# GpSimd normalises the second token tile, and a constant product supplies eps for the denominators

## The edit

DVE makes `xhat` of tile 0 only, in the normalisation behind the convolutions and in that of each attention layer. `xhat` of tile 1 is made by POOL, behind its own two powers, and the transpose of tile 1 waits for POOL. DVE's k of tile 1 now waits for the power itself. `kmh_eps` is gone: the product with 0.21 takes `kmh`, and a further product of constants (`c21` by `eps_z`, 64 columns, of which the first half is zero), issued once a layer, starts the sum in the small bank and puts the 1e-6 there. The product that averages k now adds to that bank.

```diff
-def norm_steps(before=(), ends=("apply",), order=abreast):
+def norm_steps(before=(), ends=("apply",), order=abreast, own=T):
...
-        kmh_eps = sb("kmh_eps", [P, HEADS])
+        eps_z = sb("eps_z", [P, 2 * T * HEADS])
...
             for t in range(T):
-                norm_apply(dve, steps, src, dst, power, t)
+                if t < own:
+                    norm_apply(dve, steps, src, dst, power, t)
                 if then:
                     then(t)
...
+        def second_xhat(pool, steps):
+
+            pool.wait_ge(steps.sem, steps.after("rstd", T - 1))
+            nc.gpsimd.tensor_scalar(xhat[:, 1, :], sum_t[:, 1, :], mv[:, 0, 1:2], rs[:, 1:2], ALU.subtract, ALU.mult).then_inc(steps.sem, 1)
...
             for t in range(T):
-                pe.wait_ge(vec.sem, vec.after(f"{name}{t}"))
+                if t == 1 and second:
+                    pe.wait_ge(second.sem, second.after("xhat1"))
+                else:
+                    pe.wait_ge(vec.sem, vec.after(f"{name}{t}"))
...
+            def eps_first():
+
+                pe.wait_ge(set_pool.sem, set_pool.after("eps_z"))
+                nc.tensor.matmul(small_bank[:, 0:2 * T * HEADS], c21[:], eps_z[:], start=True, stop=True)
...
+                if i == 0:
+                    eps_first()
...
-                    mm = nc.tensor.matmul(kmean, kg[:, t, :], mean_of[:, 0:1], start=(t == 0), stop=(t == T - 1))
+                    mm = nc.tensor.matmul(kmean, kg[:, t, :], mean_of[:, 0:1], start=False, stop=True, skip_group_check=True)
...
-                pe.wait_ge(vec.sem, vec.after("kmh_eps"))
-                nc.tensor.matmul(den.rearrange("p (t h) -> p t h", t=T), c21[:], kmh_eps[:].unsqueeze(1).to_broadcast([P, T, HEADS]),
-                                 start=True, stop=False)
+                pe.wait_ge(vec.sem, vec.after("kmh"))
+                nc.tensor.matmul(den.rearrange("p (t h) -> p t h", t=T), c21[:], kmh[:].unsqueeze(1).to_broadcast([P, T, HEADS]),
+                                 start=False, stop=False, skip_group_check=True)
...
                     early_kv(i + 1, m, act, vec, lambda: kv_biases(i + 2))
+                    eps_first()
...
-                turn(pe, m, xhat, turn_bank, vec, warm=q_bank[0])
+                turn(pe, m, xhat, turn_bank, vec, warm=q_bank[0], second=pool)
...
                     dve.wait_ge(pe.sem, pe.after("kv", t))
+                    power = att_pool[i - 1] if i else conv_pool
+                    dve.wait_ge(power.sem, power.after("rstd", t))
                     scaled(i, m, t, 0)
...
-                for dst, plus in ((kmh, "head21"), (kmh_eps, "head21_eps")):
-                    nc.vector.scalar_tensor_tensor(out=dst[:], in0=late[:, LATE["head"]], scalar=kmean, in1=late[:, LATE[plus]],
-                                                   op0=ALU.mult, op1=ALU.add).then_inc(m.sem, 1)
+                nc.vector.scalar_tensor_tensor(out=kmh[:], in0=late[:, LATE["head"]], scalar=kmean, in1=late[:, LATE["head21"]],
+                                               op0=ALU.mult, op1=ALU.add).then_inc(m.sem, 1)
...
             norm_power(pool, conv_pool, conv_vec)
+            second_xhat(pool, conv_pool)
...
                 norm_power(pool, m, att_vec[i])
+                second_xhat(pool, m)
```

More of the change, by code:

```diff
@@ L73 @@
             ("h1_s", FC), ("h2_s", FC), ("gain", L + 1), ("shift", L + 1), ("bq", L), ("swap", P), ("head", HEADS),
-            ("head21", HEADS), ("head21_eps", HEADS), ("headmask", D), ("cos_t", T * D), ("sin_t", T * D), ("cosF", N), ("sinF", N),
+            ("head21", HEADS), ("headmask", D), ("cos_t", T * D), ("sin_t", T * D), ("cosF", N), ("sinF", N),
             ("ln2_g", D), ("ln2_b", D), ("w3_s", D), ("f_gain", D), ("f_shift", D), ("f_b2", D))
@@ L107, in staggered @@
     return sorted(((n, t) for n in names for t in range(T)), key=lambda x: names.index(x[0]) + 1.5 * x[1])
-def norm_steps(before=(), ends=("apply",), order=abreast):
-    return [(f"{n}{t}", 1) for n, t in order((*before, "stats", "aggr"))] + [(f"{n}{t}", 1) for t in range(T) for n in ends]
+def norm_steps(before=(), ends=("apply",), order=abreast, own=T):
+    return [(f"{n}{t}", 1) for n, t in order((*before, "stats", "aggr"))] + [(f"{n}{t}", 1) for t in range(T) for n in ends
+                                                                            if n != "apply" or t < own]
 def handed_pe(i):
@@ L268, in build @@
         set_pool = Steps(sem("set_pool"), *[(name, 1) for name in ("mean_of", "half", "eps0", "eps1", "eps2", "eps3", "eps4", "eps5", "ones", "pads", "x2pad", "warm",
-                                                                   "c21", "centred")])
+                                                                   "c21", "zero_k", "eps_z", "centred")])
         q_scaled, q_biased = sem("q_scaled"), sem("q_biased")
@@ L295, in build @@
         conv_vec = Steps(sem("conv_vec"), ("tap1", TAPS), ("q_bias", 1), ("tap2", len(VEC2)), ("both", 1),
-                         *norm_steps(before=("sum",), ends=("apply", "k"), order=staggered))
-        conv_pool = Steps(sem("conv_pool"), ("tap1", TAPS - 1), ("tap2", len(pool2) - 1), ("rstd", T))
+                         *norm_steps(before=("sum",), ends=("apply", "k"), order=staggered, own=1))
+        conv_pool = Steps(sem("conv_pool"), ("tap1", TAPS - 1), ("tap2", len(pool2) - 1), ("rstd", T), ("xhat1", 1))
         att_pe = [Steps(sem(f"att_pe{i}"), ("q0", 1), ("kmean", 1), ("q1", 1), ("kvm", 1), ("den", 1), ("o0", 1), ("h_t0", 1), ("o1", 1),
@@ L301, in build @@
                          *handed_act(i + 1)) for i in range(L)]
-        att_vec = [Steps(sem(f"att_vec{i}"), ("turned0", 2), ("v0", 1), ("v1", 1), ("turned1", 2), ("kmh", 1), ("kmh_eps", 1),
-                         ("q0", 2), ("kvm", 1), ("q1", 2), ("z", 1), *norm_steps(before=("oz", "sum"), order=staggered,
+        att_vec = [Steps(sem(f"att_vec{i}"), ("turned0", 2), ("v0", 1), ("v1", 1), ("turned1", 2), ("kmh", 1),
+                         ("q0", 2), ("kvm", 1), ("q1", 2), ("z", 1), *norm_steps(before=("oz", "sum"), order=staggered, own=1,
                                                            ends=("apply", "k") if i + 1 < L else ("apply",))) for i in range(L)]
-        att_pool = [Steps(sem(f"att_pool{i}"), ("kr0", 1), ("rstd", T)) for i in range(L)]
+        att_pool = [Steps(sem(f"att_pool{i}"), ("kr0", 1), ("rstd", T), ("xhat1", 1)) for i in range(L)]
         ffn_pe = Steps(sem("ffn_pe"), ("up", T * FC), ("down", T), ("T", T))
@@ L343, in norm_apply, with normalise @@
             nc.vector.tensor_scalar(dst[:, t, :], src[t], mv[:, 0, t:t + 1], rs[:, t:t + 1], ALU.subtract, ALU.mult).then_inc(steps.sem, 1)
-        def normalise(dve, steps, src, dst, eps, power, before=(), ready=None, then=None, order=abreast):
+        def normalise(dve, steps, src, dst, eps, power, before=(), ready=None, then=None, order=abreast, own=T):
             parts = (*before, *norm_parts(dve, steps, src, eps, ready).values())
@@ L360, in norm_power, with turn @@
                 nc.gpsimd.tensor_tensor(rs[:, t:t + n], mv[:, 1, t:t + n], minus_half[:, 0:n], ALU.pow).then_inc(steps.sem, 1)
-        def turn(pe, steps, src, dst, vec, name="apply", warm=None):
+        def second_xhat(pool, steps):
+            pool.wait_ge(steps.sem, steps.after("rstd", T - 1))
+            nc.gpsimd.tensor_scalar(xhat[:, 1, :], sum_t[:, 1, :], mv[:, 0, 1:2], rs[:, 1:2], ALU.subtract, ALU.mult).then_inc(steps.sem, 1)
+        def turn(pe, steps, src, dst, vec, name="apply", warm=None, second=None):
             for t in range(T):
-                pe.wait_ge(vec.sem, vec.after(f"{name}{t}"))
+                if t == 1 and second:
+                    pe.wait_ge(second.sem, second.after("xhat1"))
+                else:
+                    pe.wait_ge(vec.sem, vec.after(f"{name}{t}"))
                 nc.tensor.transpose(dst[t][:, tile(t)], src[:, t, :], ident).then_inc(steps.sem, 1)
@@ L633, in _ @@
             early_kv(0, conv_pe, conv_act, conv_vec)
-            turn(pe, conv_pe, xhat, turn_bank, conv_vec, warm=conv_bank[0])
+            turn(pe, conv_pe, xhat, turn_bank, conv_vec, warm=conv_bank[0], second=conv_pool)
+            def eps_first():
+                pe.wait_ge(set_pool.sem, set_pool.after("eps_z"))
+                nc.tensor.matmul(small_bank[:, 0:2 * T * HEADS], c21[:], eps_z[:], start=True, stop=True)
             pe.wait_ge(att_got, 16)
@@ L659, in _ @@
                 nc.tensor.matmul(kvm_bank[:, 0:D], ks[:, 1, :], kv_p[:, 1, D:2 * D], start=False, stop=True).then_inc(m.sem, 1)
-                pe.wait_ge(set_pool.sem, set_pool.after("c21"))
-                pe.wait_ge(vec.sem, vec.after("kmh_eps"))
-                nc.tensor.matmul(den.rearrange("p (t h) -> p t h", t=T), c21[:], kmh_eps[:].unsqueeze(1).to_broadcast([P, T, HEADS]),
-                                 start=True, stop=False)
+                pe.wait_ge(vec.sem, vec.after("kmh"))
```

(16 more changed lines are left out.)

## The program it belongs to

```python
def linear_attention(x, Wq, bq, Wk, bk, Wv, bv, g, bb):      # called L = 4 times, 16 heads of 8
    q = gelu(x @ Wq + bq) + 0.21
    k = gelu(x @ Wk + bk) + 0.21
    v = x @ Wv + bv
    q_r, k_r = rope(q), rope(k)
    ...
    kmean = jnp.mean(k, axis=2, keepdims=True)
    z = 1.0 / (jnp.einsum('bhnd,bhmd->bhnm', q, kmean) + 1e-06)
    kv = jnp.einsum('bhnd,bhne->bhde', k_r, v) / n
    out = jnp.einsum('bhnd,bhde->bhne', q_r, kv) * z
    ...
    return layernorm(out + x, g, bb)
```

## Where the time went without the edit

| | before |
|---|---|
| median of 3 runs | 124.75 us (122.35 to 124.93) |
| profiled execution, its time | 122.57 us |
| profiled execution, span of its slowest core | 120.7 us |
| busy: PE | 112.7 us (93%) |
| busy: DVE | 87.9 us (73%) |
| busy: ACT | 75.2 us (62%) |
| busy: POOL | 40.9 us (34%) |
| spans of the 8 cores | 119.8 to 120.7 us |

### One profiled run, no edit

How to read it: one execution, slowest core, us unless ns; L and a number is a source line. 1 busy time by engine, 2 the same in 40 slices (tenths; PEclk the granted TensorE clock), 3 DMA queues, 4 the chain that set the end, 5 groups by cost and what they waited for, 6 DMA issues and landing times.

```text
span 120.7 us, 2585 instructions; the slowest of 8 cores (119.8 to 120.7 us)
## 1 busy us (share of the span) xinstructions
PE 112.7 (93%) x872; PEld 106.2 (88%) x872; DVE 87.9 (73%) x299; ACT 75.2 (62%) x190; POOL 40.9 (34%) x67
## 2 busy tenths in 40 slices
PE   5998899999999999989998999999998997999970
PEld 4897899999999999978995979899897996999960
DVE  2057577444899799968858989898988896899131
ACT  4080884967757699658983757576573913873320
POOL 7052368727459360024745131130503060000011
PEclk9999999999999999999999999999999999999997
DMA  4999999982999997000000000000000000000001
GB/s 83 242 270 319 289 322 343 328 307 92 271 259 338 295 314 267 0 0 3 0 8 0 3 0 0 0 5 0 3 0 0 5 0 0 0 0 5 0 0 43
DMA packets 2751, 13.32 MB, mean 110 GB/s; under 512 B 305, under 2 KB 689, under 8 KB 2354
## 3 DMA queue, kind: packets, MB, share of 16 engines
q1 hardware_dynamic: 2738, 13.15, 35.8%
HBM read 13.02 MB, written 0.13 MB: 109 GB/s over the span
## 4 chain that ended last, share of the span: by engine, by line
PE 81%; DVE 8%; DMA 3%; POOL 2%; issue 2%; ACT 1%; POOLq 0%; DVEq 0%
PE bank L478 12%; PE bank L372 10%; PE bank L377 10%; PE bank L373 10%; PE bank L614 4%; PE bank L649 4%; DMA first<-in_first 3%; PE bank L366 3%; PE bank L586 3%; PE bank L622 3%; POOL rs L360 2%; PE bank L673 2%; PE bank L382 2%; PE bank L703 2%; PE bank L674 1%
## 5 line engine op out<-in xcount | busy, mean ns | idle before, releaser
L360 POOL TENSOR_TENSOR rs<-mv,minus_half 128x1 f32<-128x1 f32 (+1 forms) x18 | 10.2, 577 | 51.5 <-DVE mv L336 51.5
L1382 POOL TENSOR_TENSOR w1lo<-expert,w1hi 128x512 fp32r<-128x512 f32 x14 | 17.9, 1294 | 12.7 <-ACT w1hi L778 12.7
L1136 DVE SCALAR_TENSOR_TENSOR p<-bank,router,g 128x256 f32<-128x256 f32 x32 | 15.3, 477 | 8.7 <-ACT g L848 6.5
L848 ACT ACTIVATE g<-bank,router 128x256 f32<-128x256 f32 x32 | 15.2, 474 | 8.5 <-PE bank L377 8.4
L372 PE MATMUL bank<-x1hi,w1hi 128*128 128x256 f32 x60 | 19.5, 325 | 0.0
L478 PE MATMUL bank<-expert,p 128*128 128x128 f32 x128 | 19.4, 276 | 0.0
L377 PE MATMUL bank<-x1lo,w1hi 128*128 128x256 f32 x64 | 17.6, 282 | 0.0
L478 PEld LDWEIGHTS bank<-expert,p 128*128 128x128 f32 x128 | 16.9, 190 | 0.3 <-ACT bank L815 0.2
L373 PE MATMUL bank<-x1hi,w1lo 128*128 128x256 f32 x60 | 16.8, 280 | 0.0
L382 PE MATMUL bank<-mean_of 128*128 128x128 f32 (+1 forms) x92 | 13.1, 287 | 0.0
L382 PEld LDWEIGHTS bank<-mean_of 128*128 128x128 f32 x92 | 12.4, 205 | 0.2
(11 more groups left out here) (219 smaller groups left out, 281.4 us busy)
## 6 DMA issues: line engine op xcount, KB each, us to landing
expert<-in_expert SPq DMA_DIRECT2D x6, 768.0 KB, 9.2
tern<-in_tern SPq DMA_DIRECT2D x1, 2816.0 KB, 18.0
att_w<-in_att_w SPq DMA_DIRECT2D x1, 1536.0 KB, 11.4
late<-in_late SPq DMA_DIRECT2D x1, 1087.5 KB, 17.2
expert<-in_expert SPq DMA_DIRECT2D x2, 512.0 KB, 7.3
expert<-in_expert SPq DMA_DIRECT2D x2, 256.0 KB, 9.1
e_b<-in_e_b SPq DMA_DIRECT2D x1, 384.0 KB, 11.6
first<-in_first SPq DMA_DIRECT2D x1, 256.0 KB, 4.2
```

The source lines that it names most:

```text
L360: nc.gpsimd.tensor_tensor(rs[:, t:t + n], mv[:, 1, t:t + n], minus_half[:, 0:n], ALU.pow).then_inc(steps.sem, 1)
L848: nc.scalar.activation(g[:, s % 2, :], gate_bank[s % 2][:, 0:N], ACT.Gelu_apprx_tanh, bias=router[:, at:at + 1]).then_inc(moe_gelu, 1)
L1136: nc.vector.scalar_tensor_tensor(out=p[:, e % 2, j, :], in0=up_bank[s % 2][:, 0:N], scalar=router[:, at:at + 1], in1=g[:, s % 2, :], op0=A ...
L1382: nc.gpsimd.tensor_tensor(w1lo[:, e % W1SETS, half], expert[:, e % SLOTS, EXPERT["w1"]][:, half], w1hi[:, e % W1SETS, half].bitcast(F32), ...
```

## Expected

The prediction took the cycle through PE to set an attention layer's length, DVE waiting on it; 0.6 us between layers, 0.1 behind the last and -0.25 behind the convolutions made about +0.45 us, so 125.2 us, range 122.8 to 126.4 us.

## On the chip

The kernel now needs 3.5% more time.

The changed kernel took 126.74 us (median of 7 runs, 126.59 to 126.96), the kernel before 122.41 us in the same comparison (7 runs): ratio 1.0352, 95% interval 1.0339 to 1.0364, slower by 4.33 us.

The account below looks back on a forecast made before the run.

Parts of the forecast that it names:

- the path: Attention layer: the cycle through PE sets its length; freed DVE time returns as idle time; xhat of tile 1 comes later.
- the price of POOL's operation: POOL's xhat of tile 1: priced at 0.54 us, from a POOL scalar operation of this size.
- way to slower: Five hand-overs: dearer POOL operation colliding with DVE loses over 0.5 us each, some 127.4 us; slower by over 2%: 0.04.
- the 0.2 us that was forecast for a hand-over between layers: Three hand-overs between layers: xhat of tile 1 ends about 0.2 us later on POOL, about 0.2 us lost at each.
- the hand-over behind the convolutions: Behind the convolutions: DVE's xhat of tile 1 took 0.69 us, so POOL should be 0.25 us earlier.
- partly hidden: Added constant product on PE: costs at most 0.31 us, partly hidden under DVE's wait for PE before kvm.
- The prediction's sum: Whole kernel: 0.6 + 0.1 - 0.25 = about +0.45 us, so 125.2 us.
- 0.29 for 0.1: Hand-over behind the last attention layer: a loss of about 0.1 us.

## Afterwards

### Why the prediction was wrong

The prediction was 125.2 us with a range of 122.8 to 126.4 us, about 0.45 us over the kernel before, and "within 2%" at 0.92. Measured was 126.74 us against 122.41 us, 3.5% slower. The forecast stood on 124.75 us, the median of three executions of before, two of which were 2.4 us above the third; from 122.41 us it would have been 122.9 us. When both kernels were run again later, the changed one took 124.38 us against 122.38 us. That this lies within the range is luck: the base was 2.3 us too high, and the loss of 2.0 us was over four times the forecast one.

**What the loss is made of.** Of the 4.33 us, 2.0 us were there both times; the rest, 2.4 us by the two medians (126.74 and 124.38 us), only the first time. The main cause of what the change itself brings, the 2.0 us, is that TensorE waits for GpSimd's xhat of tile 1: with the whole change the kernel took 124.38 against 122.38 us, at a full clock in both, and with GpSimd's xhat alone, without the constant product, it was slower by a ratio of 1.0145, against 1.0022 for the constant product alone. The 2.4 us are a granted TensorE clock of 0.81 instead of 1.00 from about 99 us to the end, in the first comparison only; that the change brings it is not shown, and without it the change is 1.6% slower, not 3.5%. In the first comparison every execution of the changed kernel had it on at least one pair of cores, and the cores that kept a clock of about 1.00 in them had spans of 121.7 to 122.5 us, those with 0.96 had 124.2 to 125.2 us, where the kernel before had 119.8 to 120.7 us.

**Right: the path.** The prediction said that the cycle through PE sets a layer's length, that the freed DVE time would come back as idle time, and that the transpose of tile 1 comes later because of POOL. The traces bear that out: in the hand-over behind the second layer DVE's idle time ahead of kvm went from 0.23 to 0.39 us, and the kernel with the constant product alone, which also frees kmh_eps on DVE, was no faster (124.73 against 124.42 us). What it did not say is that the cycle then leaves PE: in the changed kernel the chain of waits goes through POOL for about 2 us of each layer, its two powers and xhat, where before PE held all of it.

**Wrong by its size: the price of POOL's operation.** The step was "a scalar operation of this size took POOL 0.54 us", read from the one such operation of before. It took 0.80 us, and 0.86 us behind the last layer. The row used subtracts one immediate number; the new one reads two scalars for each partition from memory and does two arithmetic steps. Which of the two costs the 0.26 us no run tells. Contention with DVE is not likely, though not taken out by a run: behind the last layer DVE worked in only 0.2 us of the 0.86 us (from 93.85 to 94.04 us), and the operation was no shorter. The prediction had this as its way to slower, an operation dearer with two scalars from memory that also collides with DVE, with over 0.5 us at each of five hand-overs, and gave slower by over 2% a chance of 0.04. The dearer operation came, the collision is not seen in it, and the losses were 0.29 to 0.45 us each. Instead of the 0.2 us that was forecast for a hand-over between layers, the transpose of tile 1 came 0.52 us later, and the three layers behind the first grew by 0.44 to 0.45 us each (7.02 for 6.57 or 6.58 us).

**Wrong in sign: the hand-over behind the convolutions.** The prediction took 0.25 us off there, since DVE's xhat of tile 1 was slow in that place (0.69 us, beside POOL's sum of 0.73 us). With POOL's xhat at 0.80 us nothing is won. Counted from the start of tile 0's xhat, DVE had ended tile 1 after 1.26 us (65.05 to 66.31 us); POOL ended it after 1.40 us (64.95 to 66.35 us). The first layer grew by 0.37 us (7.26 for 6.89 us): 0.14 us from POOL and 0.23 us from the constant product (each also measured singly, in a kernel with that part alone), which the prediction had thought partly hidden.

**The sum again, with measured terms.** First layer 0.37, three layers 0.45, 0.45 and 0.44, and 0.29 us from the last xhat of tile 0 to the transposes ahead of the ternary network (8.12 for 7.83 us) make 2.00 us; the median moved by 2.00 us. The agreement to the digit is chance, as the two profiled spans differ by 1.8 us (120.7 and 122.5 us). The prediction's sum was 0.45 us. Of the 1.55 us between the sums, 0.62 us are in the first layer (0.37 for -0.25), 0.74 us in the next three (1.34 for 0.6) and 0.19 us behind the last (0.29 for 0.1). If POOL's extra 0.26 us reached the end in full at the first four hand-overs, it would make 1.04 us of them; this is an estimate, as no run took the 0.26 us out alone.

**Missing altogether: the clock.** The prediction had no term for the 2.4 us of the lower clock, though the times of before had the hint: two of three were 2.4 us above the third. That the clock fell in all seven executions of the changed kernel against at most two of the seven of before (the two at 124.75 and 124.93 us, whose clocks are not on record) makes the change a suspect, but it isn't shown: in two later comparisons, on two different chips, the changed kernel and its parts did not show it after 99 us. On one, the changed kernel had no fall at all; on the other, kernels with either part and with GpSimd in one or in four of the hand-overs had 0.81 in the expert stage instead. There the kernel before, without any part of the change, had a low mean clock too (0.962 to 0.977) and took 124.42 us, 2.0 us more than on the first of these chips, so a loss of about this size from the clock needs no change in the kernel. The idle time of TensorE behind the last attention layer was tried as the trigger, taken out and put in alone, and neither run had a late fall. What brings it stays open.

### What to carry to other kernels

Before work is moved to GpSimd off a busy engine, ask whether its result feeds the engine that sets the pace, at once and in order; here 0.34 us of VectorE work became 0.80 us of GpSimd work behind 1.07 us of its own powers, the transpose that waits for it came 0.52 us later, and a layer took 0.45 us more. Price an operation from a row with the same operands: one immediate and two scalars from memory are not the same row. And when a kernel runs on all cores, split a difference at the point where the granted clock parts, before the change is blamed for all of it: the same kernel was 3.5% and 1.6% slower.

### What the runs showed of the hardware that was not expected

- The changed kernel had a granted clock of 0.81 from 99 us to the end in one comparison (124.8 us span) and 1.00 throughout in another (122.5 us span), with the same instructions. On a further chip four kernels that differ from it only in the hand-overs and the attention layers had 0.81 in the expert stage, cores 0 to 3 from about 21 to 36 us, cores 4 to 7 from about 20 to 29 and from about 37 to 46 us, and all had 1.00 from 48 to 116 us. The kernel before took 124.42 us on that chip and 122.38 us on another.
- On GpSimd a subtract-and-multiply of 128x128 with two scalars from memory takes 0.80 us (0.797 to 0.802 in every run that has it between layers, 0.86 behind the last one), a subtraction with an immediate 0.536 us.
- VectorE's xhat took 0.69 us instead of 0.34 us in one place, from 65.62 to 66.31 us, while GpSimd ran a sum with two inputs from 65.50 to 66.23 us. The Trainium skill, "SBUF — State Buffer", section "Who interferes with whom", says that a VectorE operation in a two-port mode and a GpSimd operation lock one another out of a shared pair of ports, and that such scalar operations can enter those modes; the trace agrees so far as that VectorE's operation ended 0.08 us after GpSimd's, but which mode it ran in no run here shows. VectorE's operations with a matrix as second input took 0.28 us beside GpSimd's xhat as they did without it.
